# Rounding of streamed weight halves moved to ScalarE, with new tables of placement, in a four-layer attention kernel

### What does this kernel compute?

```python
# layer 0: attention over columns
A   = softmax(einsum('bct,bcs->bts', Wn @ inorm(x_c) + bn, Wm @ inorm(x_s) + bm))
x   = Wo @ einsum('bcs,bts->bct', Wl @ x_s + bl, A) + bo + x_c
# layer 1: 32 query heads, 8 key heads of 16; layer 2: 16 heads of 32, keys of the normed context
x   = layernorm(softmax(q @ k.T * scale + mask) @ v @ Wo + bo + x) * gamma + beta
x   = x + tanh(gate) * (softmax(where(mask, q @ k.T * scale, -inf)) @ v @ Wo.T)
# layer 3: x is the latents; keys and values of [context, x]; 16 heads of 32
r   = rmsnorm(softmax(where(mask, q @ k.T / 32, -inf)) @ v @ out_w + out_b + x) * postnorm_w
out = gelu(r @ mlp_w1 + mlp_b1) @ mlp_w2 + mlp_b2 + x
```

### What was edited?

ScalarE rounds all 31 pieces that are split while tiles run: `HI_BY_ACT` grows from 20 pieces to 31 (new: ctx 0, kv1, q1 0 and 1, o1 0, k2 1, k3 0 and 1, v3 0, up0 1, down0 1). The MLP's ten pieces stay with VectorE. The tables of places, splits, paces, norms and of who copies what are new throughout. Six jobs are kept one slot later (`LATE`). Three jobs get small matmuls ahead of them (`FILLED`), issued once their bank is free. In layer 1's finish the bank is released by the sum in place of the statistics that follow. `PLACED`, `SPLITS`, `WEIGHED_AT` and `AHEAD` are cut here: most entries move by zero to two slots or within one.

```diff
-L0_NORMS = {-2: [("stats", 1, 0), ("stats", 1, 1)], -1: [("norm", 1, 0), ("norm", 1, 1), ("stats", 2, 0), ("stats", 2, 1)],
-            3: [("norm_by_dve", 2, 1), ("norm", 2, 0), ("stats", 3, 0)], 4: [("stats", 3, 1)], 6: [("norm_by_dve", 3, 0), ("norm", 3, 1)]}
+L0_NORMS = {-2: [("stats", 1, 0), ("stats", 1, 1)], -1: [("stats", 2, 0), ("norm", 1, 0)], 0: [("stats", 2, 1), ("norm", 1, 1)],
+            3: [("stats", 3, 0)], 4: [("norm", 2, 0), ("norm_by_dve", 2, 1)], 5: [("stats", 3, 1)], 6: [("norm_by_dve", 3, 0), ("norm", 3, 1)]}
...
-          (0, 2, ("v", 0, 0, 0)), (0, 4, ("x", 1, 0)), (0, 4, ("x", 1, 1)), (0, 6, ("q", 1, 0)), (0, 9, ("q", 1, 1)), (0, 9, ("k", 1, 0)),
+          (0, 3, ("v", 0, 0, 0)), (0, 1, ("w", 0, 0)), (0, 4, ("x", 1, 1)), (0, 8, ("q", 1, 1)), (0, 5, ("q", 1, 0)), (0, 9, ("w", 1, 0)),
...
-SPLITS = [(-1, 5, ("kv1", 0), None), (-1, 9, ("ctx", 0), None), (-1, 11, ("q1", 0), None), (-1, 13, ("q1", 1), None), (-1, 14, ("o1", 0), None),
+SPLITS = [(-1, 5, ("kv1", 0), None), (-1, 10, ("ctx", 0), None), (-1, 11, ("q1", 0), None), (-1, 11, ("q1", 1), None), (-1, 13, ("o1", 0), None),
...
-LO_PACE = [(1, 3), (4, 2), (4, 4), (1, 2), (2, 4), (1, 0), (1, 4)]
-TURNED_BY_ACT = [[True, False, True, True], [True, False, False, True], [False, False, True, True], [False, True, False, False],
-                 [True, True, False, True], [True, False, True, False], [True, True, True, True]]
+LO_PACE = [(1, 4), (2, 3), (5, 6), (2, 5), (0, 6), (1, 0), (1, 4)]
+TURNED_BY_ACT = [[True, False, True, True], [True, False, False, True], [False, False, True, False], [True, False, True, False],
+                 [False, True, True, True], [True, True, True, False], [True, True, True, False]]
-KEPT_BY_ACT = {("k", 2, 0), ("k", 2, 2), ("k", 2, 3), ("k", 3, 0), ("k", 3, 1), ("k", 3, 2), ("k", 3, 3), ("k", 4, 0, 1), ("k", 4, 1, 1),
-               ("k", 4, 3, 1), ("k", 5, 0, 0), ("k", 5, 1, 1), ("k", 5, 2, 0), ("k", 5, 3, 0), ("k", 5, 3, 1), ("q", 1, 0), ("q", 1, 2),
-               ("q", 2, 0), ("q", 2, 2), ("q", 3, 0), ("q", 3, 2), ("q", 4, 1), ("q", 4, 2), ("q", 4, 3), ("q", 5, 0), ("q", 5, 3), ("v", 2, 0, 0),
-               ("v", 3, 0, 0)}
+KEPT_BY_ACT = {("k", 2, 0), ("k", 2, 1), ("k", 2, 2), ("k", 2, 3), ("k", 3, 0), ("k", 3, 3), ("k", 4, 0, 1), ("k", 4, 1, 0), ("k", 4, 1, 1),
+               ("k", 4, 3, 0), ("k", 5, 0, 1), ("k", 5, 1, 0), ("k", 5, 2, 0), ("k", 5, 3, 0), ("k", 5, 3, 1), ("q", 1, 0), ("q", 1, 2),
+               ("q", 2, 0), ("q", 2, 2), ("q", 2, 3), ("q", 3, 0), ("q", 5, 3), ("v", 0, 0, 0), ("v", 2, 0, 0), ("v", 2, 1, 0), ("v", 3, 0, 0)}
-HI_BY_ACT = {("ctx", 1), ("ctx", 4), ("ctx", 5), ("down0", 0), ("k2", 0), ("o1", 1), ("o2", 0), ("o2", 1), ("o3", 0), ("o3", 1), ("q2", 0),
-             ("q2", 1), ("q3", 0), ("q3", 1), ("up0", 0), ("up1", 0), ("up1", 1), ("v2", 0), ("v2", 1), ("v3", 1)}
+HI_BY_ACT = {("ctx", 0), ("ctx", 1), ("ctx", 4), ("ctx", 5), ("down0", 0), ("down0", 1), ("k2", 0), ("k2", 1), ("k3", 0), ("k3", 1), ("kv1", 0),
+             ("o1", 0), ("o1", 1), ("o2", 0), ("o2", 1), ("o3", 0), ("o3", 1), ("q1", 0), ("q1", 1), ("q2", 0), ("q2", 1), ("q3", 0), ("q3", 1),
+             ("up0", 0), ("up0", 1), ("up1", 0), ("up1", 1), ("v2", 0), ("v2", 1), ("v3", 0), ("v3", 1)}
...
-CLEARED_AT = (0, 5)
+CLEARED_AT = (0, 8)
-LATE = set()
+LATE = {("k", 3, 0), ("k", 3, 3), ("k", 5, 1, 1), ("k", 5, 3, 0), ("q", 1, 3), ("q", 5, 2)}
+FILLED = {("c", 3, 1): 4, ("k", 2, 1): 3, ("x", 1, 0): 4}
 
 RESIDUAL_LEAD = 2
 
-NORMS = {2: ((0, 2), (0, 6), (0, 10)), 3: ((1, 1), (1, 2), (1, 4))}
+NORMS = {2: ((0, 2), (0, 6), (0, 10)), 3: ((1, 0), (1, 2), (1, 4))}
@@ -739,9 +741,17 @@
                 if w in SPINS and b == 0:
                     spin(w)
 
+            def fill(job):
+
+                at_least(pe, mm_kept[jobs.bank(job)], jobs.before(job))
+                for _ in range(FILLED.get(job, 0)):
+                    pe.matmul(mm[jobs.bank(job)][:, 0:P], identity[:, :], identity[:, :], start=True, stop=True)
+
             def make(job):
                 kind, e = job[0:2]
                 to = mm[jobs.bank(job)]
+                if job in FILLED:
+                    fill(job)
                 if kind == "u":
                     part, n = divmod(job[1], 4)
                     pe.wait_ge(stream.lo_done, stream.split_by((f"up{part}", 1)))
@@ -1207,17 +1219,19 @@
                 n = normed_units.index(u)
                 dve.wait_ge(residual_ready, n + 1)
                 to = x if layer == 1 else r[:, group * G + b, :]
-                dve.tensor_tensor(to, mm[k][:, :], to, ALU.add).then_inc(summed, 1)
-                dve.wait_ge(summed, n + 1)
                 if layer == 1:
+                    dve.tensor_tensor(to, mm[k][:, :], to, ALU.add).then_inc(mm_kept[k], 1)
+                    dve.wait_ge(mm_kept[k], jobs.kept(job))
                     dve.memset(carrier[:, 4:5], 0.0)
-                    dve.bn_stats(stats[:, :], to).then_inc(mm_kept[k], 1)
-                    dve.wait_ge(mm_kept[k], jobs.kept(job))
+                    dve.bn_stats(stats[:, :], to).then_inc(y_measured, 1)
+                    dve.wait_ge(y_measured, n + 1)
                     dve.memset(carrier[:, 5:6], 0.0)
                     dve.bn_aggr(mv[:, :], stats[:, :]).then_inc(y_aggregated, 1)
-                    dve.wait_ge(y_aggregated, normed_units.index(u) + 1)
+                    dve.wait_ge(y_aggregated, n + 1)
                     dve.tensor_scalar(veps[:, :], mv[:, 1:2], EPS[1], None, ALU.add).then_inc(y_var_ready, 1)
                 else:
+                    dve.tensor_tensor(to, mm[k][:, :], to, ALU.add).then_inc(summed, 1)
+                    dve.wait_ge(summed, n + 1 - normed_units.index(2 * G * GROUPS))
                     dve.memset(carrier[:, 4:5], 0.0)
 
                     dve.tensor_tensor_reduce(out=mm[k][:, :], in0=to, in1=to, scale=1.0, scalar=0.0, op0=ALU.mult,
```

More of the change, by code:

```diff
@@ L301 @@
 FIRST = [sum(TILES_OF[layer] for layer, _ in SESSIONS[:e]) for e in range(len(SESSIONS) + 1)]
-PLACED = [(-1, -1, ("Mm", -1, 0)), (-1, -1, ("Mn", -1, 0)), (-1, 1, ("Mm", -1, 1)), (-1, 1, ("Mn", -1, 1)), (-1, 2, ("V", -1, 0)),
[20 rows of a table removed]
-SPLITS = [(-1, 5, ("kv1", 0), None), (-1, 9, ("ctx", 0), None), (-1, 11, ("q1", 0), None), (-1, 13, ("q1", 1), None), (-1, 14, ("o1", 0), None),
[7 rows of a table removed]
-LO_PACE = [(1, 3), (4, 2), (4, 4), (1, 2), (2, 4), (1, 0), (1, 4)]
-TURNED_BY_ACT = [[True, False, True, True], [True, False, False, True], [False, False, True, True], [False, True, False, False],
-                 [True, True, False, True], [True, False, True, False], [True, True, True, True]]
@@ L345 @@
-KEPT_BY_ACT = {("k", 2, 0), ("k", 2, 2), ("k", 2, 3), ("k", 3, 0), ("k", 3, 1), ("k", 3, 2), ("k", 3, 3), ("k", 4, 0, 1), ("k", 4, 1, 1),
-               ("k", 4, 3, 1), ("k", 5, 0, 0), ("k", 5, 1, 1), ("k", 5, 2, 0), ("k", 5, 3, 0), ("k", 5, 3, 1), ("q", 1, 0), ("q", 1, 2),
-               ("q", 2, 0), ("q", 2, 2), ("q", 3, 0), ("q", 3, 2), ("q", 4, 1), ("q", 4, 2), ("q", 4, 3), ("q", 5, 0), ("q", 5, 3), ("v", 2, 0, 0),
-               ("v", 3, 0, 0)}
-WEIGHED_AT = [-9, -4, -1, 4, 8, 12, 17, 20, 24, 29, 32, 35, 40, 43, 48, 53, 56, 61, 65, 68, 72, 76, 79, 84]
@@ L352 @@
-HI_BY_ACT = {("ctx", 1), ("ctx", 4), ("ctx", 5), ("down0", 0), ("k2", 0), ("o1", 1), ("o2", 0), ("o2", 1), ("o3", 0), ("o3", 1), ("q2", 0),
-             ("q2", 1), ("q3", 0), ("q3", 1), ("up0", 0), ("up1", 0), ("up1", 1), ("v2", 0), ("v2", 1), ("v3", 1)}
-AHEAD = {("Mm", -1, 0), ("Mn", -1, 0), ("Mn", -1, 2), ("k", 2, 2), ("k", 4, 0, 0), ("k", 4, 0, 1), ("k", 4, 1, 1), ("k", 5, 0, 0), ("o", 3, 0),
-         ("o", 5, 1), ("q", 0, 0), ("q", 0, 3), ("q", 3, 1), ("q", 4, 1), ("q", 5, 0), ("u", 0), ("u", 2), ("u", 3), ("v", 0, 0, 0),
-         ("w", 0, 0), ("v", 4, 1, 0), ("v", 4, 1, 1), ("v", 5, 0, 0), ("v", 5, 0, 1)}
@@ L359 @@
-CLEARED_AT = (0, 5)
+PLACED = [(-1, -1, ("Mm", -1, 0)), (-1, -1, ("V", -1, 0)), (-1, -1, ("Mn", -1, 0)), (-1, 1, ("Mm", -1, 1)), (-1, 1, ("Mn", -1, 1)),
[20 rows of a table added]
+SPLITS = [(-1, 5, ("kv1", 0), None), (-1, 10, ("ctx", 0), None), (-1, 11, ("q1", 0), None), (-1, 11, ("q1", 1), None), (-1, 13, ("o1", 0), None),
[8 rows of a table added]
+LO_PACE = [(1, 4), (2, 3), (5, 6), (2, 5), (0, 6), (1, 0), (1, 4)]
+TURNED_BY_ACT = [[True, False, True, True], [True, False, False, True], [False, False, True, False], [True, False, True, False],
+                 [False, True, True, True], [True, True, True, False], [True, True, True, False]]
@@ new lines @@
+KEPT_BY_ACT = {("k", 2, 0), ("k", 2, 1), ("k", 2, 2), ("k", 2, 3), ("k", 3, 0), ("k", 3, 3), ("k", 4, 0, 1), ("k", 4, 1, 0), ("k", 4, 1, 1),
+               ("k", 4, 3, 0), ("k", 5, 0, 1), ("k", 5, 1, 0), ("k", 5, 2, 0), ("k", 5, 3, 0), ("k", 5, 3, 1), ("q", 1, 0), ("q", 1, 2),
+               ("q", 2, 0), ("q", 2, 2), ("q", 2, 3), ("q", 3, 0), ("q", 5, 3), ("v", 0, 0, 0), ("v", 2, 0, 0), ("v", 2, 1, 0), ("v", 3, 0, 0)}
```

(9 more changed lines are left out.)

### What did one profiled run look like?

The page is one execution under the profiler, slowest core; times in us unless marked ns, Lnnn a source line. Parts: engine busy times, 40 slices in busy tenths (PEclk is TensorE's granted clock), DMA queues, the critical chain, the costliest instruction groups (busy, mean ns, idle before and its releaser), DMA issues.

```text
span 397.0 us, 9145 instructions; the slowest of 8 cores (394.8 to 397.0 us)
## 1 busy us (share of the span) xinstructions
PE 378.5 (95%) x3172; PEld 318.0 (80%) x3172; DVE 262.4 (66%) x1029; ACT 229.9 (58%) x762; POOL 241.1 (61%) x221
## 2 busy tenths in 40 slices
PE   7799999799998998999999999989999999999996
PEld 6456796588887987798898889877879998888885
DVE  4887638798989788746444645676783699971202
ACT  2687619999888968659526648657674441111100
POOL 2496965889765638878415437787778755950000
PEclk9999988999999999999999999999999999999999
DMA  7814364132501001543301001130411133400002
GB/s 212 245 30 105 109 142 124 55 105 64 152 2 54 2 2 54 157 137 107 107 0 55 2 2 54 54 107 2 82 54 54 54 107 106 140 21 1 0 9 98
DMA packets 9661, 29.51 MB, mean 74 GB/s; under 512 B 1168, under 2 KB 1552, under 8 KB 9616
## 3 DMA queue, kind: packets, MB, share of 16 engines
q1 hardware_dynamic: 9472, 28.91, 25.0%
q10 hardware_dynamic: 144, 0.02, 0.0%
HBM read 27.87 MB, written 1.05 MB: 73 GB/s over the span
## 4 chain that ended last, share of the span: by engine, by line
PE 80%; DVE 6%; POOL 6%; issue 4%; ACT 3%; DVEq 0%; ACTq 0%; POOLq 0%
PE t_mm L72 15%; PE t_mm L74 14%; PE t_mm L73 14%; PE t_mm L856 9%; PE t_sc L846 4%; PE t_o L866 4%; POOL t_probs L1333 3%; PE t_sc L72 3%; PE t_sc L74 3%; PE t_sc L73 3%; PE t_o L900 3%; POOL w_lo L165 3%; ACT t_probs L1033 2%; PE t_mm L780 2%; DVE t_masked L1176 1%
## 5 line engine op out<-in xcount | busy, mean ns | idle before, releaser
L1333 POOL TENSOR_TENSOR t_probs<-t_probs,t_recip 128x512 f32<-128x512 f32 x96 | 103.2, 1079 | 63.0 <-DVE t_recip L1183 62.5
L165 POOL TENSOR_TENSOR w_lo<-stage,w_hi 128x512 fp32r<-128x512 f32 x74 | 100.6, 1379 | 23.9 <-DVE w_hi L158 17.4
L1033 ACT ACTIVATE t_probs<-t_masked,t_neg_max 128x128 f32<-128x128 f32 (+1 forms) x256 | 106.1, 419 | 6.8 <-DVE t_neg_max L1176 4.4
L1176 DVE CUSTOM_DVE_ANT_0 t_masked<-t_sc,mask 128x128 f32<-128x128 f32 (+1 forms) x256 | 67.3, 318 | 7.8 <-issue 7.7
L72 PE MATMUL t_mm<-turned_hi,w_hi 128*128 128x256 f32 x240 | 71.1, 296 | 1.4 <-DVE turned_lo L1122 1.4
L74 PE MATMUL t_mm<-turned_hi,w_lo 128*128 128x256 f32 x240 | 68.1, 284 | 0.0
L73 PE MATMUL t_mm<-turned_lo,w_hi 128*128 128x256 f32 x240 | 68.0, 284 | 0.0
L856 PE MATMUL t_mm<-identity,t_probs 128*128 128x128 f32 x384 | 58.4, 279 | 6.2 <-POOL t_probs L1333 4.9
L856 PEld LDWEIGHTS t_mm<-identity,t_probs 128*128 128x128 f32 x384 | 43.5, 141 | 19.5 <-POOL t_probs L1333 10.4
L1017 ACT ACTIVATE t_probsT<-t_mm 128x512 f32<-128x512 f32 x62 | 36.8, 594 | 33.0 <-PE t_mm L856 32.0
L1033 ACT ACTIVATION_READ_ACCUMULATOR t_probs<-t_masked,t_neg_max 128x1 f32 x256 | 48.8, 191 | 0.0
(11 more groups left out here) (168 smaller groups left out, 785.4 us busy)
## 6 DMA issues: line engine op xcount, KB each, us to landing
stage<-in_weights SPq DMA_DIRECT2D x37, 512.0 KB, 3.7
stage<-in_ctxT SPq DMA_DIRECT2D x4, 512.0 KB, 4.0
t_rows<-in_rows SPq DMA_DIRECT2D x2, 768.0 KB, 5.9
l_c_sb<-in_ctx SPq DMA_DIRECT2D x4, 256.0 KB, 6.6
x_cur<-in_x SPq DMA_DIRECT2D x4, 256.0 KB, 7.0
t_r<-in_ctx SPq DMA_DIRECT2D x2, 512.0 KB, 6.6
out<-t_probsT SPq DMA_DIRECT2D x3, 256.0 KB, 2.1
t_r<-in_rows SPq DMA_DIRECT2D x1, 512.0 KB, 7.7
```

The lines of the kernel that those rows point to most:

```text
L165: pool.tensor_tensor(lo, source(self.stage(n)), as_f32(hi), ALU.subtract).then_inc(self.lo_done, 1)
L1033: last = act.activation(probs[:, t % RING, cols], masked[:, t % RING, cols], ACT.Exp, scale=-1.0, bias=neg_max[:, t % RING, n:n + 1], accu ...
L1176: last = dve.tensor_tensor_reduce(out=masked[:, t % RING, cols], in0=sc[t % TOGETHER][:, cols], in1=mask, scale=-1.0, scalar=-MASKED, op0= ...
L1333: pool.tensor_tensor(p, p, recip[:, t % RING, 0:H].unsqueeze(2).to_broadcast([P, H, BANK // H]), ALU.mult).then_inc(scaled, 1)
```

### What were the times without the change?

| | |
|---|---|
| time, median of 3 | 397.48 us (397.43 to 415.82) |
| profiled execution, its own time | 398.9 us |
| its span, slowest core (core 3) | 397.0 us |
| spans of the 8 cores | 394.8 to 397.0 us |
| mean granted TensorE clock | 0.993 on cores 2 and 3, 0.999 on core 0, 1.000 on the others |

### What did the forecast say?

TensorE was taken to bound the kernel almost everywhere, busy 378.5 of 397.0 us. From 397.5, minus 2 (waits), minus 1 (clock), plus 1 (fillers) gave about 395.5 us; predicted 395.3 us, range 391.8 to 398.6.

### What happened to the run time?

The kernel needs nearly the same time, 0.22% more.

| | before | after |
|---|---|---|
| median of 22 runs each, all runs | 406.92 us | 398.57 us |
| lowest | 397.11 us | 397.34 us |
| ratio of undisturbed runs, 95% interval | | 1.0022, 1.0013 to 1.0031 |
| span of the profiled execution (own time 398.90 us before, 398.89 us after) | 397.0 us | 397.0 us |

The change made the kernel slower by 0.2%, some 0.9 us of 397.4.

What follows compares the result with a forecast made beforehand.

Steps and rivals of the forecast that it cites:

- TensorE bounds nearly everything, and the move of roundings brings little: Whole kernel: TensorE busy 378.5 of 397.0 us, so 19.4 us less on VectorE becomes little time.
- The size of the move: Split pieces of the attention part: VectorE loses 22 casts of 882 ns, 19.4 us; ScalarE gains 22 roundings, 13.6 us.
- Of 3.1 us of TensorE's waits on VectorE 2 us come back, and 11 filling matmuls cost 1 us: Waits: turned_lo 1.4, x_cur 1.0, statistics' bank 0.7 us, 2 credited; fillers: 3 us of work, 1 outside waits.
- The clock gives 1 us back: Granted clock 0.94 and 0.92 from 40 to 80 us, some 2.8 us; fillers and shifted jobs may win 1.
- ScalarE, already full, delivers later: From 60 to 100 us: late exponentials and kept tiles add 2 us of waits, fillers 2; near 401.5 us; no separate chance.

### Why was the prediction wrong?

It forecast 395.3 us, faster by 2 us. The kernel became slower by a ratio of 1.0022 (1.0013 to 1.0031), about 0.9 us. "Full" below is a core whose mean granted clock was over 0.9975, "short fall" one from 0.985 to 0.9975.

- **TensorE bounds nearly everything, and the move of roundings brings little.** This held. VectorE has 9.9 us less to do, and full cores end at 395.3 us in place of 395.2.
- **The size of the move.** It took 22 halves at 882 ns, 19.4 us, off VectorE. That mean mixed two kinds: the 20 MLP roundings that stay take 1128 ns on average. The 20 weight halves that left took (33.2 - 21.4)/20, or 0.59 us of busy time each. With the two context halves, 1.6 us, it is 13.4 us; net of other VectorE work, which grew and wasn't taken apart, 9.9 us. ScalarE's gain, put at 13.6 us, was 8.3 us (10.3 us with the set alone and the old tables). These terms were mis-sized, though they didn't enter the forecast time.
- **Of 3.1 us of TensorE's waits on VectorE 2 us come back, and 11 filling matmuls cost 1 us.** This step failed in its balance. Of the 3.1 us, 1.4 for one operand (turned_lo) were read on a core that had been at a clock of 0.81 up to 68 us; a full core waited 0.7 us for it before the change and 1.0 after. The idle time did shrink by more than was credited: from 60 to 160 us TensorE stood idle for 5.3 us in place of 8.2. But the fillers, which stand in that stretch, take 2.95 us. Their whole length was foreseen, 3 us, and only a third of it charged. By these sums the waits were filled with dummy work rather than turned into time. But no run left the fillers out, so what the kernel would take without them is not shown.
- **What else came.** Each engine serves a fixed list, and a gap closed in one slot opened in another: ahead of the transposes of one tile near 264 us, TensorE's wait for GpSimd grew from 0.53 to 1.16 us. The 0.3 to 0.5 us that a full core had gained by then went into it. The prediction had no term for this.
- **The clock gives 1 us back.** This step failed worst, and its sign was wrong. The 0.94 and 0.92 from 40 to 80 us were a level of 0.81 on cores 2 and 3 alone, entered with TensorE fully busy; the other six cores had 1.00 there. Nothing in the order of work was shown to set it. Nor was there 1 us to take off 397.5: that median doesn't hold this loss. The execution that does took 398.9 us, and its six full cores ended at 394.8 to 395.8 us. After the change the clock lost time instead: it fell to half near 267 us, behind the gap of 1.16 us.
- **ScalarE, already full, delivers later.** This was named as the strongest way to the other side. It is real, though not at 60 to 100 us where it was put, and the new tables make up for it. The larger set of pieces for ScalarE alone, with the old tables, took 397.7 us on full cores against 395.2, 2.5 us more: 1.4 us of it before 54 us and 0.8 us near 150 us. The new tables with the old, smaller set took 404.8 us on the one full core there was. Only together do they come to 395.3.

Added up, the sum was -2 -1 +1, or -2 us (the forecast of 395.3 took another 0.2 us off without a term). Waits and fillers together, forecast at -1 us, came with everything else but the clock to +0.1 us on full cores. The clock, forecast at -1 us, came to some +0.8 us.

**The main cause of the measured loss** is that fall of the clock near 267 us. It takes 12 of 19 runs from a mean of 397.5 to 398.7 us, about 0.8 us of the 0.9, while 1 of 11 such runs of the kernel before was as slow. In one execution a core with the fall and one without it kept within 0.1 us of each other up to 266 us, and were 1.6 us apart from 270 us to the end. That the idle time at this place brings it rests on three runs, made in one series, in which the kernel before had 3 short falls in 50 cores. With one projection job of 12 matmuls moved one slot forward, alone, in the kernel before, the gap grew from 0.53 to 1.38 us, 16 of 44 cores had a short fall, and the clock was at 0.50 behind the gap. With the same job put back by a slot in the changed kernel, 2 of 56 cores had one, and with eight dummy matmuls in the gap 2 of 38, none of those profiled near 267 us; the changed kernel, in other runs, had 26 of 170.

What stays open: the length of the gap isn't the whole condition. Putting the job back shortened it by only 0.2 us, to 0.95, and yet the falls became rare; and the kernel before has a gap of 1.16 us near 62.5 us without a fall on any of its six full cores. All three edits changed the amount of TensorE's work around the gap too, and no run holds one of the two fixed. Why one core falls and its neighbour with the same gap doesn't, the traces don't tell. And the 0.2 us that are common to all runs (397.51 against 397.31) weren't taken apart.

### What carries over to other kernels?

When TensorE is 95% busy, taking 10 us of work off another engine is worth what TensorE waits for in that place, so read the waits one by one and ask what stands in the list of the engine that takes the work over. Dummy matmuls put into a wait are TensorE's work: unless a run without them shows otherwise, charge their whole length against the wait that is to come back. A gap of TensorE can cost more than itself through the clock, here 1.6 us on top of 0.6: compare all cores' clocks, and look at the level (0.50 or 0.81) before blaming or crediting the order of work. Take waits and clocks from a core of the kind that sets the median, and don't credit a loss that the median doesn't hold. A mean over a group of equal shape can still mix stages; take the duration from the instances that move.

### What did the runs show of the hardware that wasn't expected?

- The same kernel, the same gap: of eight cores in one execution three fell to half clock and five did not. Those that fell ended at 396.5 to 397.0 us, the others at 394.9 to 395.5.
- At one place of the kernel, a gap of 1.38 us brought a short fall on 36% of the cores and one of 1.16 us on 15%, with 4 to 6% where it was 0.95 us, 0.53 us or filled. At another place a gap of 1.16 us brought none on six cores.
- A half-rate stage also followed a wait of 1.93 us and one of 1.82 us for the first weights, near 8 us, and those two cores ended 2.2 and 1.7 us behind their full neighbours (397.6 against 395.4 us, 399.6 against 397.9).
- VectorE's rounding of a 128x512 half from SBUF took 0.59 us of busy time on average in the tile stages and 1128 ns in the MLP. Single ones took mostly 0.41 to 0.43 us or 1.51 to 1.56 us: 19 and 14 of the 40 weight halves before the change, with seven in between. Each of the 14 long ones lay wholly beside work of GpSimd. ScalarE's took 620 ns before and 627 ns after.
- The level of 0.81 came on pairs of cores (2 and 3, 0 and 1, or others), began at 31, 53, 57, 69 or 166 us in different executions, lasted 15 us in one and 157 to 159 us in the others profiled, and cost some 18 us in the common case (413.5 us against 395.2).
